# Rows sent to the experts as two fp16 halves and loaded by a transposing DMA, in a kernel of cross attention and routed experts

## The edit

- The second normalization is written where the first one was (`place(b).normed`). ScalarE copies it to fp16 (`halve_high`) and VectorE writes the rest (`halve_low`) into the same row of `hx` that held float32, and the rows are sent only after that.
- A block is loaded by a DMA with `transpose=True` straight into its place as operand, both halves, four slots deep; its weights and token come by a second, small DMA. The four transposes on TensorE (`turn_rows`) and both copies out of `bank[0]` are gone.
- The first four blocks are loaded ahead of the last five weight pieces.
- GpSimd splits unit tiles 0 to 3 alone, each after a wait for attention or normalization steps. Tiles 4 to 10 are split by ScalarE and VectorE at given points of the first batch.

```diff
@@ points of the shared part (AT_POINT: batches 2 and 3; AT_POINT_FIRST: batch 1)
+    (9, "down"): [("halves", 0)],
...
+    (0, "down"): [("halves_before", 0)],
-    (1, "gate"): [("assign", 0), ("attn_low", 0)],
+    (1, "gate"): [("attn_low", 0)],
+    (1, "down"): [("assign", 0)],
+    (3, "up"): [("halves", 0)],
...
+POOL_TILES = 4
+TILES_AT = {
+    (2, "up"): [4], (3, "up"): [5], (4, "gate"): [6], (5, "up"): [7], (6, "up"): [8], (7, "up"): [9],
+    (8, "up"): [10],
+}
+LOAD_BLOCKS_BEFORE = 19
...
@@ sync
+            def load_block(k):
+                slot = k % X_SLOTS
+                if k >= X_SLOTS:
+                    sp.wait_ge(eu_done, k + 1 - X_SLOTS)
+                at = sp.value_load(table[0:1, 0, k:k + 1], min_val=0, max_val=DUMP - P)
+                sp.dma_start(xT[:, slot, :, :], xs_dram[bass.ds(at, P), 0:H].bitcast(F16),
+                             transpose=True).then_inc(x_in[slot], 16)
+                sp.dma_start(meta[:, k, :], xs_dram[bass.ds(at, P), META:XW]).then_inc(meta_in[slot], 16)
...
-                if k >= 3:
-                    sp.wait_ge(xt_turned, k - 2)
-                    sp.wait_ge(meta_ready, k - 2)
-                at = sp.value_load(table[0:1, 0, k:k + 1], min_val=0, max_val=DUMP - P)
-                sp.dma_start(xblk[:, k % 3, :], xs_dram[bass.ds(at, P), :]).then_inc(x_in[k % 3], 16)
+            for k in range(X_SLOTS):
+                load_block(k)
+            for q in range(LOAD_BLOCKS_BEFORE, PIECES):
+                load_piece(q)
+            for k in range(X_SLOTS, NBLK):
+                load_block(k)
@@ gpsimd
+            routing_constants()
             inverse_deviation(0, 0)
+            pool.wait_ge(attn_ready, RT)
             split_unit_tile(0)
+            split_unit_tile(1)
             inverse_deviation(0, 1)
-            split_unit_tile(1)
-            routing_constants()
+            pool.wait_ge(normed_ready[0], RT * 2)
+            split_unit_tile(2)
             inverse_deviation(1, 0)
-            for j in range(2, 5):
+            pool.wait_ge(normed_ready[1], RT)
+            for j in range(3, POOL_TILES):
                 split_unit_tile(j)
             inverse_deviation(1, 1)
-            for j in range(5, UT):
-                split_unit_tile(j)
@@ scalar
+            def halve_high(b):
+                act.wait_ge(normed_ready[1], RT * b + RT)
+                if b >= 2:
+                    act.wait_ge(rows_sent[b - 2], 16 * TOP_K * RT)
+                nc.scalar.copy(hx16[b % 2][:, :, 0:H], place(b).normed).then_inc(rows_high, 1)
...
+            def unit_tile_high(j):
+                act.wait_ge(staged[j % 2], 16 * 3 * (j // 2 + 1))
+                if j == BORROWED:
+                    act.wait_ge(hlo_ready, KC * 2)
+                    act.wait_ge(rows_halved, 2)
+                nc.scalar.copy(weights[:, j, HI, :, :], staging[:, j % 2, :, :]).then_inc(high_split_act, 1)
...
@@ vector
+            def halve_low(b):
+                dve.wait_ge(rows_high, b + 1)
+                nc.vector.tensor_tensor(hx16[b % 2][:, :, H:2 * H], place(b).normed, hx16[b % 2][:, :, 0:H],
+                                        ALU.subtract).then_inc(rows_halved, 1)
...
+            def unit_tile_low(j):
+                dve.wait_ge(high_split_act, j + 1 - POOL_TILES)
+                nc.vector.tensor_tensor(weights[:, j, LO, :, :], staging[:, j % 2, :, :], weights[:, j, HI, :, :],
+                                        ALU.subtract).then_inc(split_dve, 1)
...
@@ tensor
-                if k + 1 < NBLK:
-                    turn_rows(k + 1)
                 expert_product(k, UP, at).then_inc(eu_done, 1)
```

More of the change, by code:

```diff
@@ L127, in build_xattn_moe @@
     XW = xs_dram.shape[1]
+    X_SLOTS = 4
+    XF = E + 4
     SPARE = E * NT
@@ L211, in at_front @@
             return a
-        normed_own = at_front(RT * H * 2).bitcast(F32).rearrange("p (t h) -> p t h", t=RT)
         xnT_own = at_front(2 * KC * S).bitcast(F16).rearrange("p (a c s) -> p a c s", a=2, c=KC)
@@ L217, in build_xattn_moe @@
         rows = [at_front(RT * H * 2).bitcast(F32) for _ in range(2)]
+        normed_own = at_front(RT * H * 2).bitcast(F32).rearrange("p (t h) -> p t h", t=RT)
         hx_even = at_front(RT * XW * 2).bitcast(F32)
@@ L225, in build_xattn_moe @@
         hx = [a.rearrange("p (t h) -> p t h", t=RT) for a in (hx_even, hx_odd[:, :])]
+        hx16 = [a.bitcast(F16).rearrange("p (t h) -> p t h", t=RT) for a in (hx_even, hx_odd[:, :])]
         class AttentionPlace:
@@ L250, in place @@
             return borrowed_place if b == 1 else own_place
-        xblk = hx_odd[:, 0:3 * XW].rearrange("p (s w) -> p s w", s=3)
-        xT = ctx_sb[:, :, :].rearrange("p t c -> p (t c)").bitcast(F16).rearrange(
-            "p (s a n) -> p s a n", s=2, a=2)
+        xT = hx_odd[:, 0:X_SLOTS * H].bitcast(F16).rearrange("p (s g n) -> p s g n", s=X_SLOTS, g=2 * KC)
+        meta = ctx_sb[:, :, :].rearrange("p t c -> p (t c)")[:, 0:NBLK * XF].rearrange("p (k w) -> p k w", k=NBLK)
         hidT = hidden[:, :, :, :].rearrange("p s a n -> p (s a n)")[:, 0:2 * 2 * DC * P].rearrange(
@@ L371, in build_xattn_moe @@
         r_step, exp_in_ready, r_exp = sem("r_step"), sem("exp_in_ready"), sem("r_exp")
-        high_split, split = sem("high_split"), sem("split")
+        high_split_pool, split_pool = sem("high_split_pool"), sem("split_pool")
+        high_split_act, split_dve = sem("high_split_act"), sem("split_dve")
         gate_done, up_done, down_done = sem("gate_done"), sem("up_done"), sem("down_done")
@@ L384, in build_xattn_moe @@
         pads_sent = sem("pads_sent")
-        x_in = [sem(f"x_in{s}") for s in range(3)]
-        xt_turned, xt_high, xt_low = sem("xt_turned"), sem("xt_high"), sem("xt_low")
+        rows_high, rows_halved = sem("rows_high"), sem("rows_halved")
+        x_in = [sem(f"x_in{s}") for s in range(X_SLOTS)]
+        meta_in = [sem(f"meta_in{s}") for s in range(X_SLOTS)]
         eg_done, es_ready, eu_done, ep_ready = sem("eg_done"), sem("es_ready"), sem("eu_done"), sem("ep_ready")
@@ L395, in build_xattn_moe, with wait_split @@
         PRIME = 1
+        def wait_split(eng, j):
+            if j < POOL_TILES:
+                eng.wait_ge(split_pool, j + 1)
+            else:
+                eng.wait_ge(split_dve, j + 1 - POOL_TILES)
         def row_tile(b, i):
@@ L410, in load_unit_tile @@
                 if j >= 2:
-                    sp.wait_ge(split, j - 1)
+                    wait_split(sp, j - 2)
                 slot = j % 2
@@ L428, in load_piece @@
                 elif slot < 2:
-                    sp.wait_ge(split, UT)
+                    wait_split(sp, UT - 1)
                 else:
@@ L461, in _ @@
                 load_unit_tile(j)
-            for q in range(PIECES):
+            def load_block(k):
[6 more added lines that the diff above has]
+                sp.dma_start(meta[:, k, :], xs_dram[bass.ds(at, P), META:XW]).then_inc(meta_in[slot], 16)
+            for q in range(LOAD_BLOCKS_BEFORE):
                 load_piece(q)
@@ L469, in _ @@
             sp.wait_ge(pads_sent, 16 * E)
-            for k in range(NBLK):
-                if k >= 3:
-                    sp.wait_ge(xt_turned, k - 2)
-                    sp.wait_ge(meta_ready, k - 2)
-                at = sp.value_load(table[0:1, 0, k:k + 1], min_val=0, max_val=DUMP - P)
-                sp.dma_start(xblk[:, k % 3, :], xs_dram[bass.ds(at, P), :]).then_inc(x_in[k % 3], 16)
+            for k in range(X_SLOTS):
[4 more added lines that the diff above has]
+                load_block(k)
         @block.gpsimd
@@ L512, in fill_spare @@
                                    pad_row[:, :]).then_inc(spare_filled, 16)
-            arrived = [0, 0]
             def split_unit_tile(j):
                 slot = j % 2
[L519 to L524, removed]
+                pool.wait_ge(staged[slot], 16 * 3 * (j // 2 + 1))
+                nc.gpsimd.tensor_copy(weights[:, j, HI, :, :], staging[:, slot, :, :]).then_inc(high_split_pool, 1)
+                pool.wait_ge(high_split_pool, j + 1)
                 nc.gpsimd.tensor_tensor(weights[:, j, LO, :, :], staging[:, slot, :, :], weights[:, j, HI, :, :],
-                                        ALU.subtract).then_inc(split, 1)
+                                        ALU.subtract).then_inc(split_pool, 1)
             def inverse_deviation(which, b):
@@ L535, in send_rows @@
                 pool.wait_ge(idx_ready, b + 1)
+                pool.wait_ge(rows_halved, b + 1)
                 for i in range(RT):
@@ L702, in attention @@
                         router_exp(b - 1)
+                    elif stage == "halves":
+                        halve_high(b)
+                    elif stage == "halves_before":
+                        halve_high(b - 1)
             piece_arrived = [0, 0, 0]
@@ L721, in piece_hi @@
                     act.wait_ge(rows_stored[0], 16)
+                    act.wait_ge(rows_stored[1], 16)
                 elif e == 3:
```

(44 more changed lines are left out.)

## The program it belongs to

```python
# x (4, 512, 512), ctx (4, 512, 256), all float32
x = x + xattn(layernorm(x), ctx, Wq, bq, Wk, bk)
#   attention = softmax((ctx Wq' + bq)(ctx Wk' + bk)')      per batch, 512 x 512
#   added     = layernorm(x) attention'
x = x + ffn(layernorm(x), ...)
#   logits = h gate_w'; softmax over E = 8 experts, the top K = 2 kept and scaled to sum 1
#   experts: silu(h w_gate[e]) * (h w_up[e]) @ w_down[e], inner width I = 352, weighted and summed
#   shared:  silu(h sw_gate) * (h sw_up) @ sw_down, inner width 1408, times sigmoid(h shared_gate_w)
```

## Where the time went without the edit

| | |
|---|---|
| time, median of 3 runs | 754.27 us (753.54 to 779.26) |
| the profiled execution's own time, its span | 755.93 us, 754.1 us |
| busy: PE, PEld, DVE, ACT, POOL | 706.1, 381.1, 344.2, 233.7, 187.8 us |
| PE busy, granted clock, 0 to 20 us | 15.55 of 20 us, 0.83 |
| 20 to 50 us | 24.30 of 30 us, 0.95 |
| 50 to 80 us | 24.68 of 30 us, 0.82 |
| 80 to 110 us | 25.34 of 30 us, 0.94 |
| 110 to 150 us | 35.05 of 40 us, 0.91 |
| 150 to 400 us | 250.00 of 250 us, 1.00 |
| 400 to 500 us | 92.71 of 100 us, 0.97 |
| 500 to 700 us | 200.00 of 200 us, 1.00 |
| 12 matmuls of a shared product (L1449), at full clock and after the wait that ends at 140.08 us | 2.75 and 5.30 us |
| 24 matmuls of it at full clock; 24 of L1464 from 485.53 us on, after a wait | 5.34 us; 7.91 us |
| start of a block's gate product (L1508) in three blocks in turn | 600.49, 606.77, 613.07 us |
| a block's load, 262.0 KB, from issue to landing | 2.8 us |
| GpSimd's split of one unit tile: high half, low half (L523, L525) | 1.46 to 1.66 us, 3.1 to 3.3 us |

### Profiler output for the unedited kernel

How to read it: one execution, slowest core, us unless ns; L and a number is a source line. 1 busy time by engine, 2 the same in 40 slices (tenths; PEclk the granted TensorE clock), 3 DMA queues, 4 the chain that set the end, 5 groups by cost and what they waited for, 6 DMA issues and landing times.

```text
span 754.1 us, 10855 instructions
## 1 busy us (share of the span) xinstructions
PE 706.1 (94%) x3808; PEld 381.1 (51%) x3808; DVE 344.2 (46%) x753; ACT 233.7 (31%) x387; POOL 187.8 (25%) x147
## 2 busy tenths in 40 slices
PE   7949979799999999999999899799999999999991
PEld 5525434244454454454444344366666666666660
DVE  3998566514352536452558754363333333333320
ACT  2515013011531132531344343233333333333320
POOL 2372057801400002200244600012222222222221
PEclk8978999899999999999999999899999999999997
DMA  8422022612300003200146972435455445444532
GB/s 281 139 83 84 1 83 85 249 56 84 115 1 0 1 1 112 87 1 1 40 149 226 319 242 76 135 95 90 85 86 86 87 85 86 85 84 87 87 43 28
DMA packets 45749, 70.99 MB, mean 94 GB/s; under 512 B 3577, under 2 KB 25337, under 8 KB 45698
## 3 DMA queue, kind: packets, MB, share of 16 engines
q1 hardware_dynamic: 33570, 41.42, 18.6%
q0 software_dynamic: 10544, 27.30, 16.6%
q10 hardware_dynamic: 1584, 1.57, 0.7%
HBM read 42.99 MB, written 27.29 MB: 93 GB/s over the span
## 4 chain that ended last, share of the span: by engine, by line
PE 83%; DVE 10%; DMA 2%; issue 2%; ACT 1%; SPq 1%; POOL 0%; ACTq 0%; DVEq 0%; POOLq 0%
PE bank L1449 26%; PE bank L1508 19%; PE bank L1464 13%; PE bank L1532 10%; PE bank L1297 4%; PE bank L1496 2%; PE bank L1245 2%; DVE arena L831 2%; PE bank L1519 2%; PE bank L1254 1%; DVE hx_odd L831 1%; PE bank L1267 1%; DVE arena L1135 1%; DMA silu_sb<-L_ffn_shared_gate_w 1%; PE bank L1311 1%
## 5 line engine op out<-in xcount | busy, mean ns | idle before, releaser
L1449 PE MATMUL bank<-hT,arena 128*128 128x512 f16 x1056 | 244.3, 384 | 8.4 <-DVE prod L1152 8.4
L1449 PEld LDWEIGHTS bank<-hT,arena 128*128 128x128 bf16 x1056 | 103.6, 99 | 133.4 <-DVE prod L1152 10.0
L1508 PE MATMUL bank<-arena,ctx_sb 128*128 x936 | 152.2, 312 | 0.0
L1464 PE MATMUL bank<-arena,hidden 128*128 128x512 bf16 x528 | 123.5, 386 | 0.0
L1508 PEld LDWEIGHTS bank<-arena,ctx_sb 128*128 128x128 f16 x936 | 91.2, 97 | 50.0 <-issue 0.2
L570 POOL DMA_INDIRECT out<-staging,token_blk x39 | 60.6, 1553 | 188.3 <-ACT staging L785 184.4
L1197 DVE TENSOR_TENSOR hidden<-bank,hidden 128x384 bf16<-128x384 f32 x39 | 21.7, 557 | 153.9 <-ACT hidden L777 153.9
L1464 PEld LDWEIGHTS bank<-arena,hidden 128*128 128x128 bf16 x528 | 52.1, 99 | 63.4 <-issue 6.7
L1532 PE MATMUL bank<-arena,hidden 128*128 (+1 forms) x351 | 82.2, 379 | 1.5 <-DVE hidden L1197 1.5
L785 ACT ACTIVATE staging<-bank,w_blk 128x512 f32<-128x512 f32 x39 | 26.8, 687 | 122.7 <-PE bank L1532 122.7
L1152 DVE TENSOR_TENSOR prod<-silu_sb,bank 128x512 f32<-128x512 f32 x44 | 30.1, 685 | 73.7 <-PE bank L1449 73.6
(11 more groups left out here) (181 smaller groups left out, 690.4 us busy)
## 6 DMA issues: line engine op xcount, KB each, us to landing
hx_odd<-xs_dram SPq DMA_DIRECT2D x39, 262.0 KB, 2.8
staging<-L_ffn_w_gate SPq DMA_DIRECT2D x6, 704.0 KB, 4.9
staging<-L_ffn_w_up SPq DMA_DIRECT2D x6, 704.0 KB, 5.1
arena<-x SPq DMA_DIRECT2D x3, 1024.0 KB, 7.4
out<-arena POOLq DMA_DIRECT2D x3, 1024.0 KB, 4.7
staging<-L_ffn_w_down SPq DMA_DIRECT2D x6, 512.0 KB, 4.0
staging<-L_ffn_sw_gate SPq DMA_DIRECT2D x11, 256.0 KB, 3.0
staging<-L_ffn_sw_up SPq DMA_DIRECT2D x11, 256.0 KB, 3.5
```

The lines of the kernel that those rows point to most:

```text
L1449: op = nc.tensor.matmul(ps[:, :], weights[:, j, wp, kind, c * P:(c + 1) * P], hT[:, t % 2, hp, c, :], start=(c == 0 and s == 0), stop=(c = ...
L1464: op = nc.tensor.matmul(out_ps[i][:, :], hidden[:, j % 3, hp, i * P:(i + 1) * P], weights[:, j, wp, DOWN, :], start=(j == 0 and s == 0), s ...
L1508: op = nc.tensor.matmul(ps[:, 0:I], xT[:, k % 2, xp, c * P:(c + 1) * P], arena[:, bass.ds(at + (part_at(0, part) + wp * low_gap(part) + c ...
```

## Expected

The prediction took TensorE to bound the kernel. Its terms, 17 (transposes) + 7 (early loads) + 24 (normalizations) - 6 (work moved to ScalarE and VectorE) = 42 us, gave 712 us, with a range of 698 to 742 us.

## On the chip

Run time went down by 6.3%.

The changed kernel takes 707.65 us (median of 4 runs, 704.17 to 707.92) against 754.9 us before (median of 4 runs, 753.54 to 779.26; the table ahead has the first three of them); the ratio is 0.9369, with a 95% interval of 0.933 to 0.9409. The run of 779.26 us was in a slower state of the chip and is left out of the ratio. The changed kernel's profiled execution took 707.85 us, with a span of 705.9 us, against 754.1 us before.

What follows compares the result with a forecast made beforehand.

Steps and rivals of the forecast that it cites:

- The two large steps: Expert blocks without the four TensorE transposes, 17 us, and early normalizations no longer slowed while GpSimd splits tiles, 24 us.
- The step on the early loads: Start of the expert stage: loading four blocks ahead removes a 4.6 us wait and slow matmuls after it, 7 us.
- the 6 us taken back: Seven tile splits and four halvings on ScalarE and VectorE mostly fit in slack but crowd batch 0, costing 6 us.
- The expert stage is TensorE's own stream: Expert stage, 39 blocks: TensorE has no gap, so dropping four transposes saves 0.44 us a block, 17 us.
- Normalization steps are slow only while GpSimd splits tiles: Early part: GpSimd's new division saves 10 us before the first batch, 6 near 100 us, 8 near 140 us.
- The way to the other side: Expert stage: transposing loads take 7.5 us, the stage follows the DMA, 770 us; slower by over 2% given chance 0.09.

## Afterwards

### Why the prediction was right, and where it was not

The forecast was 712 us with a range of 698 to 742 us; 707.65 us was measured (before 754.9, ratio 0.9369, 0.933 to 0.9409). The two large steps held. The step on the early loads had the right size for a reason that was in the main another, and the 6 us taken back did not show.

**The main cause of the gain** is twofold, and each part was shown by a run of its own. About 25 of the 48 us of the span came from ending a clash between GpSimd and VectorE in the first 175 us: with the new division of the unit tiles alone, put into the kernel before, the time fell from 755.48 to 731.78 us, and the result of batch 0 came at 149.73 us instead of 174.91. Some 16 us came from taking four float32 transposes per expert block off TensorE: with four transposes put back into the changed kernel, whose rows were still loaded turned by the DMA, it took 724.52 us, and the expert stage 262.75 us, as before (262.57), instead of 246.36. The 6 us left came at the way from the last batch into the experts.

**The expert stage is TensorE's own stream, so 0.44 us a block leave the time, 17 us in all.** Right: the period of a block fell from 6.29 to 5.85 us and the stage by 16.2 us. The copies on ScalarE and VectorE that went too gave nothing: with the transposes alone put back, a block took 6.29 us again.

**Normalization steps are slow only while GpSimd splits tiles; 24 us come back.** Right, and near in size: 25.85 us by the result of batch 0, of which 10.95 before the first shared product (forecast 10) and 14.90 in the batch (forecast 14). Part of the 10.95 is luck: 1.7 us were gained before the first slow normalization, 1.4 us of them because eight float32 matmuls took 5.29 us instead of 6.67, and they took 6.70 us in another kernel with the changed kernel's program there. With GpSimd's order of before put back for its four tiles the first product started at 59.05 us instead of 48.41 and the kernel took 719.63 us; with the other seven tiles given back to GpSimd it took 725.86 us, with waits of 4.66 and 4.93 us restored. What is behind it the forecast left open, and a run showed it: with GpSimd's instructions of 1536 columns merely cut into three of 512, the kernel before took 737.99 us, and four normalizations beside them 3.60 us instead of 9.73. So VectorE's instruction waits for the end of the one that GpSimd is in. By the Trainium skill, page "SBUF — State Buffer", section "SBUF: two separate sides", the shared pair of ports is "an **exclusive lock**, not a bandwidth split"; the run with the instructions cut in three agrees (3.60 us beside the same work that cost 9.73).

**Four early loads remove the wait for the first block and the slow clock behind it, 7 us.** The wait and the slow clock went, but this step named the smaller of two causes. With the blocks loaded behind all weight pieces again the changed kernel took 709.5 us, and TensorE had no wait for the first block. In the kernel before, TensorE's program had the turning of the first block *ahead* of the last two down products; it waited 4.61 us for a DMA with 24 ready matmuls behind the wait, and then ran them in 7.91 us instead of about 5.3. With the turning gone from the program nothing holds these 24 matmuls; that this order is the larger cause is read from the two programs and the traces, as no run changed the order alone. Wait, turning (0.88 us) and slow clock come to 8.1 us in the trace of before. Of this, loading early was worth 2.7 us: from the start of the last 36 down products to the end the kernel with late loads took 254.9 us and the changed one 252.2, in part because VectorE stood 4.81 us for the first block's data and TensorE then 1.54 us for VectorE. The order is left with 5 to 6 us. That the last batch shows 6.13 us and not more is for the most part chance in the clock: behind a wait of 2.38 us in both kernels, 12 matmuls took 2.76 us before and 4.30 us after.

**Seven tile splits and four halvings on ScalarE and VectorE take back 6 us.** This term was mis-sized, and it is why the forecast came out 4 us too high: without it the sum is 48 us, and the span fell by 48.2. The gains in the start and in batch 0 were not below the forecast, batches 1 and 2 gained 0.01 us together, and giving the seven tiles back to GpSimd only lost time (725.86 us). So the new work fitted in the slack of the units, within the 1 us or so that a mark can move by: VectorE was 44% busy and ScalarE 33% of the span after.

**The way to the other side, a transposing load slower than a block's 5.85 us,** did not come: it landed in 3.2 us in the median, 5.3 at most, against 2.8 us for the plain load.

### What to carry to other kernels

- Where VectorE's short SBUF instructions take several times their usual length, look for a GpSimd instruction that ends just as they do; put GpSimd's long work where VectorE reads PSUM or has slack, or, if it must stay, cut its instructions shorter: cutting them in three gave about 17 us up to the result of batch 0, where moving the work gave about 24 (both without the 1.7 to 1.8 us of the faster first matmuls).
- In a stage whose engine never idles, an instruction taken off its stream comes back in full (0.44 us a block here), and copies beside it may be worth nothing; check then that the replacement (here the DMA) is under the new period.
- A wait of an in-order engine costs only if nothing ready stands ahead of it: move it behind the ready work before making the transfer earlier. Look at the other engines' waits for the same transfer too: here VectorE's passed on to TensorE as 1.54 us.

### What the hardware showed that was not expected

- VectorE and GpSimd took turns: in the stretch from 46.96 us of the kernel before, with both at work without pause, VectorE got one instruction in at each end of a GpSimd instruction, which is why four short instructions cost 9.73 us beside instructions of 1.5 and 3.1 us. A step of 128x32 took 2.80 us instead of 0.19.
- The transposing load costs SyncE's sequencer 1.27 us to issue, against 0.34 us for the plain one, and the packets of the kernel went from 45,749 to 86,930, those under 512 B from 3,577 to 49,753, for the same bytes (41.42 and 41.43 MB on the queue). The time of the queue's packets rose only from 18.6% to 22.2% of the engines' span.
- A wait of TensorE of the same length, 2.38 us in the last batch, was followed by 12 matmuls in 2.76 us in the kernel before and in 4.30 us in the kernel after. The change doesn't decide between the two: the changed kernel with its blocks loaded late has the same program up to there and took 2.76 us. What does stays open; it moves a time by 1.5 us, and a forecast of slow clock behind a short wait is uncertain by as much.
